# One 32-byte gap in the on-chip layout of a split-fp32 kernel, with a reordered first batch, another closing order and a gathered adapter matrix

### What is the reference?

```python
H = x @ W.T + (x @ A[idx].T) @ Bm[idx].T * scalings[idx]
amp = sigmoid(H @ amp_w + amp_b);  ph = tanh(H @ ph_w + ph_b) * pi
h = (cos(ph) + sin(ph)) * amp
for l in range(2):
    ent = (h @ ent_w[l] + ent_b[l]) @ ent_pw[l] + ent_pb[l]
    h = layer_norm(h + ent, ln3_g[l], ln3_b[l])
    t = einsum("bsd,pdf->pbsf", h, path_w[l]) + path_b[l]
    interf = sum_p(t * (cos(phase[l]) + sin(phase[l])))
    h = layer_norm(h + interf, ln4_g[l], ln4_b[l])
return x + h
```

### What was edited?

- A tensor `apart` of 32 bytes a partition, which nobody reads or writes, lies between `z_l` and `mb_h`. So everything in `mb` and `stage` is 32 bytes further from x, h and z than before. (`a_raw` goes, and `a_stack` grows by as many bytes.)
- B is no longer loaded for all 8 adapters in one transfer; the rows of the 4 batches' adapters, with their scalings, are gathered by the index. High and low part lie side by side in one set of weights, so that the product with `mb` takes two matmuls where it took three. Q is written back in five parts and read as one stack of 5 x 16 rows in place of 4 x 16.
- The first block of amp weights is loaded from ScalarE's queue, and its high part is made by VectorE.
- In batch 0 the split of P, a stage tile and a bias spread stand at other places of their engines' orders.
- The last four tiles' results: before, VectorE made the four scales, ScalarE and GpSimd applied those of tiles 0 and 1, and VectorE closed tiles 3 and 2 in this order; now GpSimd makes the scales of tiles 0 to 2, and VectorE does all four final operations, tile 3 last.

```diff
...
         bias = sb("bias", [P, STAGES, D])
-        a_raw = sb("a_raw", [P, B, KT * RANK])
         path_t = sb("path_t", [P, KT, D])
...
         rstd = sb("rstd", [P, 16])
-        a_stack = sb("a_stack", [P, B * KT, 4, RANK], F32R)
+        a_stack = sb("a_stack", [P, B * KT, PARTS, RANK], F32R)
         p_stack = sb("p_stack", [P, T], F32R)
         q_stack = sb("q_stack", [P, 2 * D], F32R)
         x_h = sb("x_h", [P, KT, T], F32R)
@@ -124,6 +123,7 @@
         h_l = sb("h_l", [P, KT, T], F32R)
         z_h = sb("z_h", [P, KT, T], F32R)
         z_l = sb("z_l", [P, KT, T], F32R)
+        apart = sb("apart", [P, 8])
         mb_h = sb("mb_h", [P, KT, 2 * D], F32R)
         mb_l = sb("mb_l", [P, KT, 2 * D], F32R)
         stage_h = sb("stage_h", [P, STAGES, KT, D], F32R)
@@ -140,7 +140,8 @@
         ring_h = [h_h[:, 0:2, :], h_h[:, 2:4, :], z_h[:, 0:2, :], z_h[:, 2:4, :]]
...
         tile = [work[:, 2, :], work[:, 3, :]]
-        b_raw = work[:, 2, :]
+        b_raw = [work[:, 2, b * (KT * RANK + 1):(b + 1) * (KT * RANK + 1)] for b in range(B)]
+        a_raw = path_t[:, 0, 0:B * KT * RANK].rearrange("p (b c) -> p b c", b=B)
         half_sum, half_eps = sumsq[:, 0:1], sumsq[:, 1:2]
...
-        am_h, am_l = late_l[:, 0, :], late_l[:, 1, :]
+        am = late_l[:, 0, :].rearrange("p (k c) -> p k c", k=KT)
+        am_part = late_l[:, 0, :].rearrange("p (k j b r) -> p k j b r", k=KT, j=2, b=B)
 
 
         mod_pool = nc.dram_tensor("mod_pool", (L * 2 * KT, P), F32, kind="Internal").ap()
-        q_pool = nc.dram_tensor("q_pool", (NADAPT, 2, RANK, 2 * D), F32, kind="Internal").ap()
+        q_pool = nc.dram_tensor("q_pool", (B, PARTS, RANK, 2 * D), F32, kind="Internal").ap()
...
                 sp.dma_start(amp[:, k, :], wc[k]).then_inc(w_in[k], 16)
-                sp.dma_start(fold[:, k, 0:D], ap[k, :, 0:D]).then_inc(amp_in[k], 16)
+                if k:
+                    sp.dma_start(fold[:, k, 0:D], ap[k, :, 0:D]).then_inc(amp_in[k], 16)
                 sp.dma_start(fold[:, k, D:2 * D], ap[k, :, D:2 * D]).then_inc(ph_in[k], 16)
...
             sp.dma_start(idx_i[:, :], idx.partition_broadcast(P)).then_inc(small_in, 16)
-            sp.dma_start(b_raw, bt).then_inc(b_in, 16)
             adapter = []
 
             def load_stack(bb):
 
-                rows = q_pool[bass.ds(adapter[bb], 1)].rearrange("o h r c -> (o h r) c")
-                sp.dma_start(q_stack[0:2 * RANK, :].bitcast(F32), rows).then_inc(stack_in, 16)
-                for j in (2, 3):
-                    sp.dma_start(q_stack[j * RANK:(j + 1) * RANK, :].bitcast(F32), rows[0:RANK]).then_inc(stack_in, 16)
+                sp.dma_start(q_stack[0:PARTS * RANK, :].bitcast(F32),
+                             q_pool[bb].rearrange("j r c -> (j r) c")).then_inc(stack_in, 16)
...
                 if g == 2 * RING - 1:
 
                     sp.wait_ge(q_lo, 2)
-                    sp.dma_start(q_pool[:, 0], q_h.bitcast(F32)).then_inc(pooled, 16)
-                    sp.dma_start(q_pool[:, 1], q_l.bitcast(F32)).then_inc(pooled, 16)
+                    half = B * RANK
+                    for j, rows in ((0, q_h[0:half, :]), (1, q_l[0:half, :]), (2, q_h[0:half, :]),
+                                    (3, q_h[0:half, :]), (4, q_h[half:P, :])):
+                        sp.dma_start(q_pool[:, j], rows.bitcast(F32)).then_inc(pooled, 16)
                 if g == RING - 1:
                     sp.wait_ge(small_in, 32)
                     for bb in range(B):
                         adapter.append(sp.value_load(idx_i[0:1, bb:bb + 1], min_val=0, max_val=NADAPT - 1))
+                    for bb in range(B):
+                        sp.dma_start(b_raw[bb], bt[bass.ds(adapter[bb], 1)].rearrange(
+                            "o p c -> (o p) c")).then_inc(b_in, 16)
                     for bb in range(B):
                         sp.dma_start(a_raw[:, bb, :], aa[bass.ds(adapter[bb], 1)].rearrange(
...
-                if not with_next:
-                    for n, i in enumerate(POOL_OUT):
-                        sp.wait_ge(pool_out, n + 1)
-                        sp.dma_start(out[b, :, i, :], res_tile(b, i)).then_inc(stored[i], 16)
-                for n, i in enumerate(range(NT) if with_next else DVE_OUT):
+                for n, i in enumerate(range(NT)):
                     sp.wait_ge(out_done, b * NT + n + 1)
                     sp.dma_start(out[b, :, i, :], res_tile(b, i)).then_inc(stored[i], 16)
                 if b < B - 2:
...
+            def last_scale(i):
+
+                c, one = slice(3 * NT + i, 3 * NT + i + 1), slice(0, 1)
+                pool.wait_ge(sq_done, sq_at[B - 1, i])
+                own.inc(nc.gpsimd.tensor_tensor(var[:, c], sumsq[:, c], eps_sum[:, one], ALU.add), pool)
+                own.inc(nc.gpsimd.tensor_tensor(corr[:, c], var[:, c], newton_a[:, one], ALU.mult), pool)
+                pool.wait_ge(rooted, i + 2)
+                own.inc(nc.gpsimd.tensor_tensor(var[:, c], root[:, c], root[:, c], ALU.mult), pool)
+                own.inc(nc.gpsimd.tensor_tensor(var[:, c], var[:, c], corr[:, c], ALU.mult), pool)
+                own.inc(nc.gpsimd.tensor_tensor(var[:, c], var[:, c], newton_b[:, one], ALU.add), pool)
+                nc.gpsimd.tensor_tensor(rstd[:, c], root[:, c], var[:, c], ALU.mult).then_inc(r_done, 1)
+
...
 
+            act.dma_start(fold[:, 0, 0:D], ap[0, :, 0:D]).then_inc(amp_in[0], 16)
             for k in range(KT):
                 act.wait_ge(w_in[k], 16)
                 nc.scalar.activation(x_h[:, k, :], amp[:, k, :], ACT.Copy).then_inc(hi_done, 1)
-                for landed, c in ((amp_in[k], slice(0, D)), (ph_in[k], slice(D, 2 * D))):
+                for landed, c in ((amp_in[k], slice(0, D)), (ph_in[k], slice(D, 2 * D)))[k == 0:]:
                     act.wait_ge(landed, 16)
                     nc.scalar.activation(mb_h[:, k, c], fold[:, k, c], ACT.Copy).then_inc(hi_done, 1)
-            act.wait_ge(b_in, 16)
-            nc.scalar.activation(am_h[:, :], b_raw, ACT.Copy).then_inc(b_hi, 1)
...
+            act.wait_ge(b_in, B * 16)
+            for b in range(B):
+                nc.scalar.activation(am_part[:, :, 0, b, :],
+                                     b_raw[b][:, 0:KT * RANK].rearrange("p (k r) -> p k r", k=KT), ACT.Copy,
+                                     scale=b_raw[b][:, KT * RANK:KT * RANK + 1]).then_inc(b_hi, 1)
             for m in range(KT):
                 act.wait_ge(m_mm, m + 1)
                 nc.scalar.activation(fold[:, m, 0:D], bank[m][:, :], ACT.Copy).then_inc(m_act, 1)
             for h in range(2):
                 act.wait_ge(q_mm, h + 1)
-                nc.scalar.activation(q_h[:, h * D:(h + 1) * D], bank[h][:, :], ACT.Copy,
-                                     scale=col[:, SCALE:SCALE + 1]).then_inc(q_hi, 1)
+                nc.scalar.activation(q_h[:, h * D:(h + 1) * D], bank[h][:, :], ACT.Copy).then_inc(q_hi, 1)
             act.wait_ge(a_in, B * 16)
             adapters = a_raw[:, :, :].rearrange("p b (k r) -> p (b k) r", r=RANK)
-            for j in range(3):
+            for j in (0, 1, 2, 4):
                 nc.scalar.activation(a_stack[:, :, j, :], adapters, ACT.Copy).then_inc(a_split, 1)
...
-            def root_last(b, i, count, eps):
-
-                c = slice(3 * NT + i, 3 * NT + i + count)
-                act.wait_ge(sq_done, sq_at[b, i + count - 1])
+            def root_last(b, i, eps):
+
+                c = slice(3 * NT + i, 3 * NT + i + 1)
+                act.wait_ge(sq_done, sq_at[b, i])
                 nc.scalar.activation(root[:, c], sumsq[:, c], ACT.Abs_reciprocal_sqrt,
                                      bias=eps[:, 0:1]).then_inc(rooted, 1)
-
-            def scale_out(i):
-
-                n = 3 * NT + i
-                act.wait_ge(pair_set, 1)
-                act.wait_ge(gained, (B - 1) * NT + i + 1)
-                nc.scalar.activation(turn[i], turn[i], ACT.Copy, scale=rstd[:, n:n + 1]).then_inc(scaled, 1)
 
             def half_square(h):
...
-                    if b == 0 and m == 2:
-                        p_high(b + 1, p_bank(b))
-                        stage_tile(2, 3)
+                if b == 0:
+                    p_high(b + 1, p_bank(b))
+                    stage_tile(2, 3)
...
-                    token_square(b, 0)
-                    token_square(b, 1)
-                    root_last(b, 0, 2, eps_sum)
-                    scale_out(0)
-                    token_square(b, 2)
-                    root_last(b, 2, 1, eps_sum)
+                    for i in range(NT - 1):
+                        token_square(b, i)
+                        root_last(b, i, eps_sum)
                     half_square(0)
-                    scale_out(1)
                     half_square(1)
                     act.wait_ge(half_set, 1)
-                    root_last(b, 3, 1, half_eps)
+                    root_last(b, NT - 1, half_eps)
 
...
             def fold_low(k):
-                dve.wait_ge(hi_done, 3 * k + 1)
```

(125 more changed lines are left out.)

### What does the profiler show before the change?

One profiled execution on the slowest core, in us unless ns is written; L12 is line 12 of the kernel. 1 busy time (PEld: TensorE's weight loads), 2 busy tenths in 40 slices (PEclk: granted clock), 3 DMA queues, 4 the chain that ended last, 5 costly groups with the idle time before them and its releaser, 6 DMA issues.

```text
span 419.7 us, 5197 instructions
## 1 busy us (share of the span) xinstructions
PE 408.5 (97%) x1833; PEld 335.7 (80%) x1833; DVE 302.3 (72%) x444; ACT 246.1 (59%) x403; POOL 66.5 (16%) x118
## 2 busy tenths in 40 slices
PE   8999999999999999999999999999999999999991
PEld 7888887888888887788888788888888888877881
DVE  4786995699499989785658565665938376578866
ACT  5746643657883987575746448763653875543432
POOL 4170000000000000060034120013340003711012
PEclk9999999999999999999999999999999999999997
DMA  7773676467346322000001600000220001001002
GB/s 252 292 300 105 211 242 271 151 195 253 103 152 214 112 100 102 0 0 2 0 27 52 251 2 0 2 21 4 102 100 0 2 0 66 36 0 52 26 25 100
DMA packets 13021, 41.16 MB, mean 98 GB/s; under 512 B 2354, under 2 KB 2370, under 8 KB 11844
## 3 DMA queue, kind: packets, MB, share of 16 engines
q1 hardware_dynamic: 12996, 40.84, 28.1%
HBM read 35.58 MB, written 5.25 MB: 97 GB/s over the span
## 4 chain that ended last, share of the span: by engine, by line
PE 90%; DVE 4%; issue 2%; ACT 2%; DMA 1%; DVEq 0%; SPq 0%
PE bank L1545 36%; PE bank L1403 25%; PE bank L1476 19%; PE bank L1450 2%; PE bank L1480 2%; PE bank L1390 1%; DVE work L1126 1%; PE bank L1581 1%; DMA fold<-in_ap 1%; PE bank L1424 1%; PE bank L1503 1%; PE bank L1578 1%; DVE raw L1225 0%; ACT h_h L782 0%; ACT fold L794 0%
## 5 line engine op out<-in xcount | busy, mean ns | idle before, releaser
L1545 PE MATMUL bank<-h_h,stage_h 128*128 128x512 f32 x128 | 50.2, 392 | 0.0
L1476 PE MATMUL bank<-x_h,mb_h 128*128 128x512 f32 x128 | 49.9, 390 | 0.0
L1476 PE MATMUL bank<-x_l,mb_h 128*128 128x512 f32 x128 | 49.8, 389 | 0.0
L1476 PE MATMUL bank<-x_h,mb_l 128*128 128x512 f32 x128 | 49.8, 389 | 0.0
L1545 PE MATMUL bank<-h_h,stage_l 128*128 128x512 f32 x128 | 49.8, 389 | 0.0
L1545 PE MATMUL bank<-h_l,stage_h 128*128 128x512 f32 x128 | 49.8, 389 | 0.0
L560 POOL TENSOR_TENSOR raw<-raw,fold 128x512 f32<-128x512 f32 x12 | 16.5, 1409 | 174.4 <-PE bank L1545 152.0
L1176 DVE TENSOR_TENSOR fold<-bank,fold 128x512 f32<-128x512 f32 x8 | 5.5, 691 | 32.2 <-ACT fold L803 32.2
L603 ACT ACTIVATE h_h<-raw 128x1024 fp32r<-128x1024 f32 x15 | 15.8, 1062 | 21.2 <-DMA raw<-in_ent 11.3
L1545 PEld LDWEIGHTS bank<-h_l,stage_h 128*128 128x128 f32 x128 | 24.0, 188 | 5.2 <-issue 0.2
L1545 PEld LDWEIGHTS bank<-h_h,stage_h 128*128 128x128 f32 x128 | 24.0, 188 | 5.2 <-issue 0.2
(11 more groups left out here) (263 smaller groups left out, 1039.7 us busy)
## 6 DMA issues: line engine op xcount, KB each, us to landing
raw<-in_ent SPq DMA_DIRECT2D x24, 512.0 KB, 4.4
work<-in_ent SPq DMA_DIRECT2D x8, 512.0 KB, 4.3
raw<-in_path SPq DMA_DIRECT2D x6, 512.0 KB, 3.7
raw<-in_xr SPq DMA_DIRECT2D x3, 1024.0 KB, 4.8
out<-raw SPq DMA_DIRECT2D x12, 256.0 KB, 2.5
fold<-in_ap SPq DMA_DIRECT2D x8, 256.0 KB, 6.1
amp<-in_xt SPq DMA_DIRECT2D x2, 1024.0 KB, 5.1
path_t<-in_xt SPq DMA_DIRECT2D x2, 1024.0 KB, 5.8
```

Source lines behind the costliest of these rows:

```text
L1476: nc.tensor.matmul(dst, a[:, k, c], v[:, k, :], start=k == 0 and n == 0, stop=False)
L1545: last = nc.tensor.matmul(dst, a, v, start=k == 0 and p == 0, stop=k == KT - 1 and p == 2)
```

### How long did it take before?

| | before |
|---|---|
| median of 3 runs | 421.26 us (421.08 to 421.81) |
| profiled execution | 421.47 us, span 419.7 us |
| granted TensorE clock, mean | 0.993 |
| TensorE matmul busy | 408.5 us, 97%, 1,833 matmuls |
| VectorE, ScalarE, GpSimd busy | 302.3, 246.1, 66.5 us |
| matmuls of L1476 | 384 |
| matmuls of L1545 with one operand in x, h, z, one in stage | 756 |
| TensorE's longest named waits | 1.0 us (start), 0.6 us (L1499, batch 0), 0.4 us (L1575) |

### What did the forecast say?

The prediction took TensorE's product stream to bound the kernel. Without the pad, 1.8 + 0.5 + 0.6 + 2.2 = 5.1 us saved gave 416.2 us; likeliest was 416.0 us, range 402.0 to 418.0.

### Did it help?

The edit cost 1.0% of the run time.

The kernel became slower: 425.76 us (424.70 to 426.79, 4 runs) against 421.25 us (421.08 to 421.81, 4 runs), ratio 1.0101 with a 95% interval of 1.0069 to 1.0132. The four executions lie in two pairs, 424.70 and 424.80, 426.73 and 426.79; the profile is of the one of 424.80 us.

What follows compares the result with a forecast made beforehand.

Steps and rivals of the forecast that it cites:

- two cases as nearly even: 1,236 matmuls with operands shifted by 32 bytes: up to -16.7 us, or nothing, with nothing the likelier single case.
- The 13.5 ns beyond the columns: Each 512-column product: 226.8 ns against 213.3 ns of columns; the rest either parted by the pad or a fixed price.
- two reads that meet in memory: Operand reads of 1,236 matmuls: if they collide and the pad parts them, up to -16.7 us, 404 us or less.
- the slower case: Same matmuls: the offset makes reads meet more often, 7 ns each, +8.7 us, 424.9 us; slower had chance 0.04.
- The shorter Q product: Product that makes Q: 16 matmuls in place of 24 in 5.44 us, about -1.8 us, held as certain.
- The tail: Kernel's end: -1.1 us from a 128x1 VectorE operation, -0.7 from closing operations, perhaps 0.4 more from a scale on GpSimd.
- Batch 0: Reordering in batch 0: can take the single idle 0.6 us of TensorE there.
- The start: First block of amp weights: issued on a second queue at about 0.73 us instead of 1.19 us, -0.5 us.
- the sum from the rows: Whole kernel without the pad: Q product 1.8, start 0.5, batch 0 0.6 and tail 2.2 us, 5.1 us saved.

### Why was the prediction wrong?

The prediction saw that the pad acts on 1,236 matmuls and that its effect would decide the sign. It held two cases as nearly even, that the pad does nothing or that it saves up to 16.7 us, and gave slower a chance of 0.04. This is the step that failed: the pad makes these matmuls longer. **The main cause of the measured outcome is the pad: with 32 unused bytes between the operands that move and the weights, and nothing else changed, the kernel took 428.93 us instead of 421.64 us, +7.3 us.** With the pad alone taken out, the changed kernel took 418.96 us instead of 425.76 us. Each 512-column matmul with one operand on either side takes about 6.4 ns more: the twelve of a gate's slice 2.80 us instead of 2.72, 96 of the stages 22.50 us instead of 21.88.

Point by point:

- *The 13.5 ns beyond the columns.* Twelve matmuls of 512 columns in 2.72 us are 226.8 ns each, 213.3 ns of it columns at 2.4 GHz. The prediction took the difference for something that a shift could only remove or leave. With 32, 64 and 128 unused bytes in the kernel before it grew to about 20 ns in the gates' slices (428.6 to 429.3 us for the kernel), and with 256 bytes it was about 13.5 ns again (422.06 us). So part of the time of a matmul does hang on the distance between the operands, and the distance of the kernel before, where the arrays in question lie a multiple of 256 bytes apart, is the cheaper of the two cases that the runs found (the arrays of x, h, z, `mb` and `stage` have 8,192 bytes and more a partition each and lie one behind another). Whether the 13.5 ns could be had by any layout stays open; no run went under 2.72 us.
- *What meets what.* The prediction thought of two reads that meet in memory. By the trace of the changed kernel, the product with both operands behind the pad kept 389 ns. The product of `p_stack` and `q_stack`, both ahead of the pad, became longer (396 against 390 ns), though the pad lies only between it and its neighbours. That fits a streamed operand that is disturbed by the load of the following weights, but does not show it: eight of these 32 products are followed by a matmul that has both operands ahead of the pad, and they became longer too (393 against 389 ns). The durations of matmuls are modelled, and no run separated the two reads any further, so how the distance acts stays open. The Trainium skill, "TensorE: Matmul & The Clock Gate", section "Step-by-step: what each phase is for", says that the engine has two independent read ports and that loading the next weights does not take read bandwidth from the running matmul; in this kernel the time of the stream changed by 2.8% with nothing but the distance of the two arrays. Whether it is the load of the weights that slows the stream is not shown; that the distance matters is. The section "Wait — 56ns, not 53.3ns?" of that page has 215.7 ns for 512 columns; by this trace it is 226.8 ns at best.
- *The evidence at hand.* The prediction said that the trace has no pair at another distance. It named the slower case (7 ns more for each, 424.9 us) and then almost dropped it; that this time lies near the measured one is in part luck, as the pad cost less (7.3 us, not 8.7) and the rest of the change gave less (2.7 us, not 5.1). A term of unknown sign with 1,236 occurrences had to get a chance on both sides: 3 ns each would take 3.7 of the 5.1 us that it hoped for.
- *The shorter Q product*, forecast at -1.8 us: right. 24 matmuls in 5.44 us became 16 in 3.65 us.
- *The tail*, forecast at -2.2 us: right. From the last matmul's start to the end of the span it was 8.8 us and is 6.3 us. Before, VectorE's 128x1 operation took 1.24 us from 412.55 us on, and GpSimd's 512-column addition 1.26 us from 412.51 us on; in the changed kernel the operation takes 0.16 us. The Trainium skill, "SBUF — State Buffer", section "Summary: rules for kernel authors", says that where a VectorE operation has two SBUF inputs and a GpSimd operation reads SBUF, the second to issue is blocked until the first has finished; this pair in the trace agrees. GpSimd's small operations in the new order cannot bring it back there: the last of them ends at 417.81 us, and VectorE's operation starts at 418.91 us.
- *Batch 0*, forecast at up to -0.6 us: right in direction, too small. In the changed kernel without the pad it took 61.1 instead of 62.9 us from the start of its first stage to that of its last, -1.7 us.
- *The start*, forecast at -0.5 us: missed. The amp block lands earlier, but the first product now waits for W (3.69 us in flight, landed at 4.42 us) and its split, and starts at 5.12 instead of 5.18 us; in the traces without the pad W was in flight for 3.48 to 3.97 us, and it started at 4.91 to 5.40 us. And the change also cuts the warm-up ahead of the first product from `WARM = 9` to `WARM = 7`, a line that the diff above leaves out and that the prediction did not price: without the pad the first twelve products took 4.72 us, eight of them at the pace of the lower clock level, and with nine warm-up products 3.30 us, and the kernel 417.39 instead of 418.96 us. Seven do not always start slowly: the traced execution of the changed kernel, 424.80 us, needed 3.05 us for the first twelve. The two pairs of its executions, 2 us apart, fit such a start, good or bad; the slower ones have no trace, so this is argued and not shown.
- *Not forecast: the folds between 31 and 66 us.* They lost about 1.8 us: the chain is 1.3 us ahead behind the Q product (31.42 against 32.71 us) and 0.5 us behind at the P product (65.98 against 65.50 us). Q is now written in five parts of 256 KB in place of two of 512 KB: SyncE needs 5.8 us to issue them in place of 1.4, and then waits 10.1 us for their landing in place of 5.7, ahead of the next weight blocks. With the load of the first batch's Q rows, and with it this wait, moved four weight blocks later, 0.8 us came back, and the weight block that was in flight together with the writes still took 12.95 us to land. That the writes cost the rest is argued.

Together, without the pad and with the nine warm-up products, the rest of the change is worth 4.4 us (417.39 against 421.82 us), where the sum from the rows gave 5.1. The sum came near in part by luck: the folds' 1.8 us and the start's missing gain were terms against it, and 1.1 us more from batch 0 and 0.3 us more from the tail made up for 1.4 us of them. The pad's sign was wrong.

### What carries over to other kernels?

A piece of layout takes part in every matmul whose two operands lie on either side of it: a few nanoseconds times a thousand matmuls outweighed here all that the rest of the change saved (7.3 against 2.7 us). Where TensorE streams without a gap, measure the time of twelve matmuls before and after each move of an array, and start from a distance that is a multiple of 256 bytes: both such distances measured here were cheap, and the three others were not. When a term's sign cannot be read from the trace, let its size on both sides set the range.

### What did the runs show of the hardware?

- The time of a 512-column matmul in a dense stream depends on the distance between the array that streams and the one that gives weights: 226.8 ns at distances that differ by 0 or 256 bytes from the kernel before, about 233 ns at 32, 64 and 128 bytes for the twelve matmuls of a gate's slice. The first 84 matmuls of the weight folds took 19.04 us at 0 and 256 bytes, 19.62 and 19.52 at 32 and 128, and only 19.23 at 64. The shifts by 64, 128 and 256 bytes have one execution each.
- It is not the same for short matmuls. The 24 of 256 columns that end the kernel start 119.6 ns apart before (410.90 less 408.15 us, over 23) and 117.0 ns apart with the pad in the changed kernel (416.71 less 414.02 us): there the shift makes them shorter, by about 2.6 ns. It is the pad: with it alone in the kernel before, the groups of these matmuls are listed with 279 to 280 ns instead of 282 to 283, and in the changed kernel without it with 283.
- Between two kernels that differ only in seven or nine 128x128 warm-up products ahead of the first product, the medians were 1.6 us apart (418.96 and 417.39 us). The clock record of the profile did not show the slow stretch in the one with seven; the distance of the starts, 427 ns, did. Seven did not always bring it: in the changed kernel's trace there is none.
